# Graph attention with 12 heads on one core: moving three projection jobs and two steps of the copy order

## The chip, the cores and the metric

The kernel runs on one core of a Trainium2 chip. The metric is the device time of one execution in microseconds. The kernel before takes 793.01 us, the median of three runs (791.02 to 793.13 us).

## The reference

The reference takes 32 graphs of 256 nodes with 384 features each, and for each graph a dense matrix of edge weights of which few are not zero. It computes attention with 12 heads of width 32, masked by the edges, and normalises the sum of input and attention:

```python
q, k, v = heads(x @ Wq + bq), heads(x @ Wk + bk), heads(x @ Wv + bv)
scores = einsum('bhqd,bhkd->bhqk', q, k) / sqrt(32) + beta * adj
scores = where(adj > 0, scores, -9e15)
out = einsum('bhqk,bhkd->bhqd', softmax(scores), v)
result = layernorm(x + out)          # eps 1e-5, no scale, no shift
```

All is float32. Here B = 32 graphs (called items below), N = 256 nodes in T = 2 tiles of 128, D = 384 features in C = 3 chunks of 128, H = 12 heads in G = 3 groups of J = 4 heads.

## The kernel before

The program is written with its own semaphores, and the order of the instructions on each engine is fixed by loops. The main loop on each engine runs over the item n and in it over the head h. Below, one pass of the inner loop is called slot h, and s = 12n + h is the running number of the head.

In slot h TensorE does first T(h) (`turn`, L338): four transposes that turn the two 128x256 tiles of head h's exponentials into one bank of PSUM (two such banks, `t_bank`). Then it does the jobs that `jobs_of(n, h)` names for this slot. In slots 0, 4 and 8 it then computes the scores of the next four heads (`scores`, L325), called S here, into the four banks `s_bank`.

The jobs share two banks of PSUM, `j_bank`, taken in turn in the order of the list `ring`. They are:

- X c: three of these transpose the input of the item after the next (L279). ScalarE takes the bank as the rounded high part (L381) and VectorE then takes the rest as the low part (L445).
- Q g, K g: nine matmuls (L270) each, for group g of the next item. ScalarE takes Q (L377), VectorE takes K (L442).
- V t: nine matmuls (L267), for tile t of the next item. ScalarE takes it (L379).
- O g: the product of values and turned probabilities of group g of this item, or for g = 2 of the item before (L290). ScalarE takes it (L383).
- G g: the transpose of what O g gave (L298), taken by VectorE with the division by the row sums (L452).

A job's first matmul waits until the job two places ahead of it in `ring`, and all before that one, have been taken by both engines (`wait_taken`). T(h) waits for the exponentials of head h and for the copy of head h - 2, which has the same bank. O g waits for the copies of all four heads of its group (`wait_copied`). S waits until VectorE has read the four banks of the group before.

ScalarE does in each slot `exps(s + 2)`, two exponentials with their row sums (L366), then, in slots 1, 4, 7 and 10, the copy of the turned head out of PSUM (`copy_turned`, L390), then what it takes of the slot's jobs. VectorE computes in `maxima(s)` the masked scores and their row maxima (two instructions, L430) and copies the turned heads of the other eight slots (L462), again followed by its share of the jobs. In slot h it does `maxima(s + 3)` where h % 4 is 1 or 2, and where h % 4 is 3 it does the copy first and then `maxima(s + 3)` and `maxima(s + 4)`. GpSimd makes the bias from the edges, adds the residual and does most of the layer norm; the last item's norm is VectorE's (`norm_last`).

Each engine works strictly in the order of its program, and one item behind another: there is no barrier between items. SyncE issues the loads of x and of the edges two items ahead of their use, and the stores.

Of the kernel before, what the change touches and what calls it, by code (L numbers as in the profile page):

```python
# [31 lines left out]
def graph_attention_program(nc, x, adj, wq, bq, wk, bk, wv, bv, beta, out):  # L32
    B, N, D = x.shape
    HD = 32
    H = D // HD
    T = N // P
    C = D // P
    G = D // P
    J = P // HD
# [10 lines left out]
    def jobs_of(n, h):  # L50
        jobs = {
            0: (("O", 2, n - 1),),
            1: (("Q", 0, n + 1),),
            2: (("G", 2, n - 1), ("K", 0, n + 1)),
            3: (("V", 0, n + 1),),
            4: (("O", 0, n),),
            5: (("X", 0, n + 2), ("Q", 1, n + 1)),
            6: (("G", 0, n), ("K", 1, n + 1)),
            7: (("X", 1, n + 2), ("Q", 2, n + 1)),
            8: (("O", 1, n),),  # L60
            9: (("X", 2, n + 2), ("K", 2, n + 1)),
            10: (("G", 1, n),),
            11: (("V", 1, n + 1),),
        }.get(h, ())
        return tuple(job for job in jobs if 0 <= job[2] < B)

# [19 lines left out]
    with ctx:  # L86
# [95 lines left out]
        def wait(eng, s, value):  # L182

            if value > 0:
                eng.wait_ge(s, value)
# [7 lines left out]
        def wait_job(eng, job):  # L193
            eng.wait_ge(job_ready, place[job] + 1)

        def by_scalar(h):

            return h % 3 == 1
# [160 lines left out]
        @block.scalar  # L359
        def _(act):  # L360
            def exps(s):
                n, h = s // H, s % H
                wait(act, turned, s - NX + 1)
                for t in range(T):
                    act.wait_ge(max_ready, T * s + t + 1)
                    nc.scalar.activation(probs[:, (T * s + t) % (T * NX), :], neg_scores[:, (T * s + t) % (T * NH), :],  # L366
                                         ACT.Exp, bias=neg_max[:, n % 2, t, h:h + 1], scale=-1.0,
                                         accum_out=row_sum[:, n % 2, t, h:h + 1]).then_inc(exp_ready, 1)

            def take(job):  # L370
                kind, a, n = job
                if kind not in ACT_JOBS:
                    return
                b = j_bank[place[job] % NJ]
                wait_job(act, job)
                if kind == "Q":
                    ins = nc.scalar.activation(qk[:, n % 2, 0, a, :], b[:, 0:N], ACT.Identity, bias=qk_bias[:, 0, a:a + 1])  # L377
                elif kind == "V":
                    ins = nc.scalar.activation(v_sb[:, n % 2, a, :], b[:, 0:D], ACT.Identity)  # L379
                elif kind == "X":  # L380
                    ins = nc.scalar.activation(xt_high[:, n % 2, a, :], b[:, 0:N], ACT.Identity)  # L381
                else:
                    ins = nc.scalar.activation(heads_t[:, (G * n + a) % 2, :], b[:, 0:N], ACT.Identity)  # L383
                ins.then_inc(taken_a, 1)

            def copy_turned(s):
                act.wait_ge(turned, s + 1)
                if s >= NP:
                    wait_job(act, ("O", (s - NP) % H // J, (s - NP) // H))
                nc.scalar.activation(probs_t[:, s % NP, :, :], t_bank[s % NT][:, :].rearrange("p (k q) -> p k q", k=T),  # L390
                                     ACT.Identity).then_inc(probs_t_a, 1)

            for job in first_jobs[:C]:
                take(job)
            for n in range(3):
                if n == 0:
                    act.wait_ge(w_scaled, 2)
                else:
                    act.wait_ge(w_in[n], DMA)
                nc.scalar.activation(w_high[:, n, :, :], w_raw[:, n, :, :], ACT.Identity).then_inc(w_high_ready, 1)  # L400
            for job in first_jobs[C:]:
                take(job)
            for h in range(2):
                exps(h)
            for n in range(B):
                for h in range(H):
                    s = H * n + h
                    if s + 2 < B * H:
                        exps(s + 2)
                    if by_scalar(h):  # L410
                        copy_turned(s)
                    for job in jobs_of(n, h):
                        take(job)
            take(last_jobs[0])

        @block.vector
        def _(dve):
            def take_wait():

                dve.sem_inc(passed_v, 1)  # L420

            def maxima(s):
                n, h = s // H, s % H
                dve.wait_ge(scores_ready, s + 1)
                if h == 0:
                    dve.wait_ge(bias_ready, n + 1)
                for t in range(T):
                    wait(dve, exp_ready, T * (s - NH) + t + 1)
                    take_wait()
                    nc.vector.tensor_tensor_reduce(  # L430
                        neg_scores[:, (T * s + t) % (T * NH), :], s_bank[h % J][:, t * N:(t + 1) * N],
                        bias_sb[:, n % 2, t, :], -1.0, BIG, ALU.add, ALU.min,
                        neg_max[:, n % 2, t, h:h + 1]).then_inc(max_ready, 1)
# [24 lines left out]
            def copy_turned(s):  # L458
                dve.wait_ge(turned, s + 1)
                if s >= NP:  # L460
                    wait_job(dve, ("O", (s - NP) % H // J, (s - NP) // H))
                nc.vector.tensor_copy(probs_t[:, s % NP, :, :], t_bank[s % NT][:, :].rearrange(  # L462
                    "p (k q) -> p k q", k=T)).then_inc(probs_t_v, 1)

            def invert(n, g):

                dve.wait_ge(exp_ready, T * (H * n + J * (g + 1)))
                nc.vector.reciprocal(inv_sum[:, n % 2, :, J * g:J * (g + 1)],
                                     row_sum[:, n % 2, :, J * g:J * (g + 1)]).then_inc(inv_ready, 1)

            def edges(n):

                dve.wait_ge(adj_in[n % 2], (n // 2 + 1) * DMA)
                wait(dve, bias_ready, n)
                nc.vector.tensor_scalar(not_edge[:, :, :], adj_sb[:, n % 2, :, :], 0.0, MASKED,
                                        ALU.is_le, ALU.mult).then_inc(not_edge_ready, 1)

            def moments(n, t):
                if t == 0:
                    dve.wait_ge(y_ready, n + 1)  # L480
                nc.vector.bn_stats(stats[:, t, :], y_sb[:, t, :]).then_inc(stats_ready, 1)  # L481

            def gather_moments(n):
                wait(dve, normed, T * n)
                for t in range(T):
                    dve.wait_ge(stats_ready, T * n + t + 1)
                    take_wait()
                    nc.vector.bn_aggr(mean_var[:, t, :], stats[:, t, :]).then_inc(moments_ready, 1)  # L488

            def seed(n):  # L490
                dve.wait_ge(var_ready, n + 1)
                nc.vector.tensor_scalar(half_bits[:, :], var_eps[:, :].bitcast(I32), 1, None,
                                        ALU.logical_shift_right).then_inc(half_ready, 1)
# [61 lines left out]
            for n in range(B):  # L555
                for h in range(H):
                    s = H * n + h
                    if h % J in (1, 2) and s + 3 < B * H:
                        maxima(s + 3)
                    if not by_scalar(h):  # L560
                        copy_turned(s)
                    if h % J == 3:
                        for ahead in (s + 3, s + 4):
                            if ahead < B * H:
                                maxima(ahead)
                    if h == 0 and n + 1 < B:
                        edges(n + 1)
                    if h % J == 0:
                        if h > 0:
                            invert(n, h // J - 1)  # L570
                        elif n >= 1:
                            invert(n - 1, G - 1)
                    if h == 8 and n >= 1:
                        for t in range(T):
                            moments(n - 1, t)
                        gather_moments(n - 1)
                    if h == 9 and n >= 1:
                        seed(n - 1)
                    for job in jobs_of(n, h):
                        take(job)  # L580
# [106 lines left out]
```

## Time and profile before

| what | value |
|---|---|
| median of three runs | 793.01 us (791.02 to 793.13) |
| profiled execution | 793.13 us |
| its span | 791.3 us |
| TensorE busy | 757.2 us, 96% |
| TensorE weight loads | 631.3 us, 80% |
| VectorE busy | 613.0 us, 77% |
| ScalarE busy | 594.3 us, 75% |
| GpSimd busy | 419.8 us, 53% |

The span runs from the first to the last instruction that the profile recorded, and the remaining 1.8 us of the profiled execution lie around it. Matmuls are pipelined: a row's duration is that of one instruction from start to end, and the next one starts before it is over. What TensorE needs for a piece of work is therefore read from the start of one piece to the start of the next.

### The profile page before, as it was taken

To read this page: it belongs to the slowest core of one execution; us is meant where nothing else is said; L and a number is where in the kernel's file an instruction comes from. 1 tells how busy PE (TensorE), PEld (TensorE's weight loads), DVE (VectorE), ACT (ScalarE), POOL (GpSimd) and SP (SyncE) were. 2 spreads that over 40 slices of the span, in tenths; PEclk is the share of its full clock that TensorE was granted. 3 is DMA by queue.
4 is the path that set the end of the run, shared out by engine and by line. 5 is a ranking of instruction groups with operands and counts; after the bars stand their busy time and mean duration, and the time that the engine had idled before them with its cause. 6 is when DMAs were issued, how large, how long until landed. Compare 5 with 4: busy or idle time off the path is not lost. (4 is left out here: it accounts for less than half of the span.)

```text
span 791.3 us, 23359 instructions
## 1 busy us (share of the span) xinstructions
PE 757.2 (96%) x7296; PEld 631.3 (80%) x7296; DVE 613.0 (77%) x2391; ACT 594.3 (75%) x2020; POOL 419.8 (53%) x660
## 2 busy tenths in 40 slices
PE   4899999999999999999999989999999999999982
PEld 4788888888888888888888878888888888888861
DVE  3578777788877787877778867787877778887785
ACT  3587777777777778777778767778777778777781
POOL 2503566544566644556654456645556654556643
PEclk9999999999999999999999999999999999999995
DMA  5200111101111100111110111101111110111001
GB/s 166 68 2 2 55 55 55 55 2 55 55 55 55 55 24 33 54 55 55 55 55 2 55 55 54 55 19 38 55 54 55 55 52 5 55 55 55 22 22 40
DMA packets 28537, 37.02 MB, mean 47 GB/s; under 512 B 2560, under 2 KB 28416, under 8 KB 28416
## 3 DMA queue, kind: packets, MB, share of 16 engines
q1 hardware_dynamic: 28416, 35.53, 14.0%
q8 instruction: 61, 1.00, 0.5%
q14 instruction: 60, 0.49, 0.2%
HBM read 22.94 MB, written 12.58 MB: 45 GB/s over the span
## 5 line engine op out<-in xcount | busy, mean ns | idle before, releaser
L366 ACT ACTIVATE probs<-neg_scores,neg_max 128x256 f32<-128x256 f32 x768 | 379.7, 499 | 2.9 <-DVE neg_max L430 2.6
L430 DVE CUSTOM_DVE_ANT_0 neg_scores<-s_bank,bias_sb 128x256 f32<-128x256 f32 x768 | 283.6, 419 | 103.0 <-PE s_bank L325 100.5
L338 PE MATMUL t_bank<-ident,probs 128*128 128x128 f32 x1536 | 235.9, 276 | 4.6 <-DVE probs_t L462 2.7
L338 PEld LDWEIGHTS t_bank<-ident,probs 128*128 128x128 f32 x1536 | 176.2, 141 | 40.4 <-ACT probs L366 27.3
L462 DVE COPY probs_t<-t_bank 128x512 f32<-128x512 f32 x256 | 176.0, 687 | 21.8 <-PE t_bank L338 21.5
L366 ACT ACTIVATION_READ_ACCUMULATOR probs<-neg_scores,neg_max 128x1 f32 x768 | 146.1, 190 | 0.0
L270 PE MATMUL j_bank<-xt_high,w_high 128*128 128x256 f32 x576 | 117.5, 313 | 1.7 <-ACT w_high L400 1.7
L325 PE MATMUL s_bank<-qk 32*128 32x256 f32 x1536 | 110.4, 401 | 0.9 <-DVE neg_max L430 0.9
L648 POOL TENSOR_SCALAR o_sb<-y_sb,rstd,shift 128x384 f32<-128x384 f32 x62 | 102.6, 1660 | 9.7 <-POOL shift L643 9.7
L290 PE MATMUL j_bank<-probs_t,v_sb 128*32 128x256 f32 x1536 | 103.7, 387 | 1.6 <-DVE probs_t L462 1.3
L325 PEld LDWEIGHTS s_bank<-qk 32*128 32x128 f32 x1536 | 69.5, 184 | 42.1 <-issue 40.0
L632 POOL TENSOR_SCALAR var_eps<-mean_var 128x2 f32<-128x2 f32 x31 | 5.9, 191 | 181.1 <-DVE mean_var L488 181.1
L270 PE MATMUL j_bank<-xt_low,w_high 128*128 128x256 f32 x576 | 100.5, 283 | 0.0
L270 PE MATMUL j_bank<-xt_high,w_low 128*128 128x256 f32 x576 | 100.5, 283 | 0.0
L270 PEld LDWEIGHTS j_bank<-xt_high,w_high 128*128 128x128 f32 x576 | 81.8, 192 | 16.3 <-issue 7.5
L377 ACT ACTIVATE qk<-j_bank,qk_bias 128x256 f32<-128x256 f32 x96 | 45.4, 473 | 61.5 <-PE j_bank L270 61.5
L390 ACT ACTIVATE probs_t<-t_bank 128x512 f32<-128x512 f32 x128 | 75.6, 591 | 13.9 <-PE t_bank L338 9.8
L379 ACT ACTIVATE v_sb<-j_bank 128x384 f32<-128x384 f32 x64 | 31.4, 491 | 68.9 <-PE j_bank L267 68.9
L270 PEld LDWEIGHTS j_bank<-xt_low,w_high 128*128 128x128 f32 x576 | 82.9, 191 | 0.0
L270 PEld LDWEIGHTS j_bank<-xt_high,w_low 128*128 128x128 f32 x576 | 82.5, 190 | 0.0
L601 POOL TENSOR_SCALAR adj_beta<-adj_sb,beta_col 128x512 f32<-128x512 f32 x32 | 66.2, 2070 | 12.5 <-DMA adj_sb<-in_adj_dram 12.5
L290 PEld LDWEIGHTS j_bank<-probs_t,v_sb 128*32 128x32 f32 x1536 | 42.9, 109 | 33.3 <-issue 18.2
(53 smaller groups left out, 963.3 us busy)
## 6 DMA issues: line engine op xcount, KB each, us to landing
x_sb<-in_x_dram SPq DMA_DIRECT2D x32, 384.0 KB, 3.7
out_dram<-o_sb SPq DMA_DIRECT2D x31, 384.0 KB, 2.8
adj_sb<-in_adj_dram SPq DMA_DIRECT2D x32, 256.0 KB, 4.0
w_raw<-in_L_gnn_Wq_dram SPq DMA_DIRECT2D x1, 576.0 KB, 4.8
w_raw<-in_L_gnn_Wk_dram SPq DMA_DIRECT2D x1, 576.0 KB, 6.6
w_raw<-in_L_gnn_Wv_dram SPq DMA_DIRECT2D x1, 576.0 KB, 8.2
out_dram<-o_sb SPq DMA_DIRECT2D x2, 192.0 KB, 1.9
bv_row<-in_L_gnn_bv_dram SPq DMA_DIRECT2D x1, 192.0 KB, 4.9
```

The lines of the kernel that those rows point to most:

```text
L270: mm = pe.matmul(b[:, 0:N], wp[:, q, c, a * P:(a + 1) * P], xp[:, n % 2, c, :], start=(m == 0), stop=(m == 3 * C - 1))
L290: mm = pe.matmul(b[HD * j:HD * (j + 1), 0:N], v_sb[:, n % 2, k, h * HD:(h + 1) * HD], probs_t[:, (H * n + h) % NP, k, :], start=(k == 0), ...
L325: mm = pe.matmul(s_bank[j][:, t * N:(t + 1) * N], qk[rows, n % 2, 0, g, t * P:(t + 1) * P], qk[rows, n % 2, 1, g, :], start=True, stop=True)
L338: mm = pe.transpose(b[:, k * N + t * P:k * N + (t + 1) * P], probs[:, (T * s + t) % (T * NX), k * P:(k + 1) * P], ident[:, :])
L366: nc.scalar.activation(probs[:, (T * s + t) % (T * NX), :], neg_scores[:, (T * s + t) % (T * NH), :], ACT.Exp, bias=neg_max[:, n % 2, t, h ...
L377: ins = nc.scalar.activation(qk[:, n % 2, 0, a, :], b[:, 0:N], ACT.Identity, bias=qk_bias[:, 0, a:a + 1])
L379: ins = nc.scalar.activation(v_sb[:, n % 2, a, :], b[:, 0:D], ACT.Identity)
L390: nc.scalar.activation(probs_t[:, s % NP, :, :], t_bank[s % NT][:, :].rearrange("p (k q) -> p k q", k=T), ACT.Identity).then_inc(probs_t_a, 1)
L430: nc.vector.tensor_tensor_reduce(neg_scores[:, (T * s + t) % (T * NH), :], s_bank[h % J][:, t * N:(t + 1) * N], bias_sb[:, n % 2, t, :], - ...
L462: nc.vector.tensor_copy(probs_t[:, s % NP, :, :], t_bank[s % NT][:, :].rearrange("p (k q) -> p k q", k=T)).then_inc(probs_t_v, 1)
L601: nc.gpsimd.tensor_scalar(adj_beta[:, :, :], adj_sb[:, n % 2, :, :], 0.0, beta_col[:, 0:1], ALU.max, ALU.mult).then_inc(adj_beta_ready, 1)
L648: nc.gpsimd.tensor_scalar(o_sb[:, n % 2, t, :], y_sb[:, t, :], rstd[:, t:t + 1], shift[:, t:t + 1], ALU.mult, ALU.subtract).then_inc(norme ...
```

## The change

Three things are changed. In the table of jobs, V 1 moves from slot 11 to slot 7, X 1 and Q 2 from slot 7 to slot 9, K 2 from slot 9 to slot 10 and X 2 from slot 9 to slot 11. On ScalarE the copy of the turned head, where there is one, comes ahead of the exponentials of the slot. On VectorE, where h % 4 is 3, `maxima(s + 3)` comes ahead of the slot's copy and not behind it; where the slot has no copy on VectorE (slot 7), the order stays.

```diff
-            7: (("X", 1, n + 2), ("Q", 2, n + 1)),
+            7: (("V", 1, n + 1),),
             8: (("O", 1, n),),
-            9: (("X", 2, n + 2), ("K", 2, n + 1)),
-            10: (("G", 1, n),),
-            11: (("V", 1, n + 1),),
+            9: (("X", 1, n + 2), ("Q", 2, n + 1)),
+            10: (("G", 1, n), ("K", 2, n + 1)),
+            11: (("X", 2, n + 2),),
...
+                    if by_scalar(h):
+                        copy_turned(s)
                     if s + 2 < B * H:
                         exps(s + 2)
-                    if by_scalar(h):
-                        copy_turned(s)
...
-                    if h % J in (1, 2) and s + 3 < B * H:
+                    if h % J != 0 and s + 3 < B * H:
                         maxima(s + 3)
                     if not by_scalar(h):
                         copy_turned(s)
-                    if h % J == 3:
-                        for ahead in (s + 3, s + 4):
-                            if ahead < B * H:
-                                maxima(ahead)
+                    if h % J == 3 and s + 4 < B * H:
+                        maxima(s + 4)
```

## Rows read from the trace of the kernel before

**Rows 1.** The page: TensorE busy, and its granted clock in 40 slices.

```profile
PE 757.2 (96%) x7296; PEld 631.3 (80%) x7296; DVE 613.0 (77%) x2391; ACT 594.3 (75%) x2020; POOL 419.8 (53%) x660
PEclk9999999999999999999999999999999999999995
```

**Rows 2.** Timeline of TensorE, item 16: start us, us, engine, line, operation.

```profile
404.76 0.60 PE L338 MATMUL t_bank<-ident,probs 128*128 128x128 f32 x4
...
409.65 0.62 PE L270 MATMUL j_bank<-xt_high,w_high 128*128 128x256 f32 x3
...
410.82 0.60 PE L338 MATMUL t_bank<-ident,probs 128*128 128x128 f32 x4
...
412.83 0.60 PE L338 MATMUL t_bank<-ident,probs 128*128 128x128 f32 x4
413.36 1.07 PE L290 MATMUL j_bank<-probs_t,v_sb 128*32 128x256 f32 x16
...
415.44 0.66 PE L338 MATMUL t_bank<-ident,probs 128*128 128x128 f32 x4
...
417.21 0.60 PE L338 MATMUL t_bank<-ident,probs 128*128 128x128 f32 x4
...
419.11 0.60 PE L338 MATMUL t_bank<-ident,probs 128*128 128x128 f32 x4
...
419.90 0.59 PE L270 MATMUL j_bank<-xt_high,w_high 128*128 128x256 f32 x3
...
421.03 0.60 PE L338 MATMUL t_bank<-ident,probs 128*128 128x128 f32 x4
421.60 1.07 PE L290 MATMUL j_bank<-probs_t,v_sb 128*32 128x256 f32 x16
...
423.68 0.66 PE L338 MATMUL t_bank<-ident,probs 128*128 128x128 f32 x4
...
425.46 0.60 PE L338 MATMUL t_bank<-ident,probs 128*128 128x128 f32 x4
...
426.11 0.60 PE L338 MATMUL t_bank<-ident,probs 128*128 128x128 f32 x4
...
428.14 0.60 PE L338 MATMUL t_bank<-ident,probs 128*128 128x128 f32 x4
```

**Rows 3.** Timeline of VectorE, item 16, around the takes of K 0 and K 1.

```profile
411.02 0.48 DVE L442 TENSOR_SCALAR qk<-j_bank,qk_bias 128x256 f32<-128x256 f32 x1 [0.43 <-PE j_bank L270]
411.46 0.69 DVE L462 COPY probs_t<-t_bank 128x512 f32<-128x512 f32 x1
412.07 0.41 DVE L430 CUSTOM_DVE_ANT_0 neg_scores<-s_bank,bias_sb 128x256 f32<-128x256 f32 x1
...
412.75 0.42 DVE L430 CUSTOM_DVE_ANT_0 neg_scores<-s_bank,bias_sb 128x256 f32<-128x256 f32 x1
...
419.31 0.48 DVE L442 TENSOR_SCALAR qk<-j_bank,qk_bias 128x256 f32<-128x256 f32 x1 [0.28 <-PE j_bank L270]
```

**Rows 4.** Timeline of ScalarE, item 16, slots 1 and 4.

```profile
408.06 0.60 ACT L390 ACTIVATE probs_t<-t_bank 128x512 f32<-128x512 f32 x1 [0.27 <-PE t_bank L338]
409.13 0.47 ACT L377 ACTIVATE qk<-j_bank,qk_bias 128x256 f32<-128x256 f32 x1 [0.47 <-PE j_bank L270]
...
413.42 0.50 ACT L366 ACTIVATE probs<-neg_scores,neg_max 128x256 f32<-128x256 f32 x1
...
414.40 0.58 ACT L390 ACTIVATE probs_t<-t_bank 128x512 f32<-128x512 f32 x1
414.88 0.38 ACT L383 ACTIVATE heads_t<-j_bank 128x256 f32<-128x256 f32 x1
```

**Rows 5.** Timeline of TensorE, item 18, slot 5.

```profile
465.02 0.66 PE L279 MATMUL j_bank<-ident,x_sb 128*128 128x128 f32 x2 [2.16 <-DMA x_sb<-in_x_dram]
```

**Rows 6.** Windows: busy us (and count) of each engine, granted clock, DMA share, GB/s.

```profile
464.70:468.10 3.40, 3.08 (x15) 3.11 (x16) 1.20 (x5) 0.85 (x3) 0.61 (x1) 0.51 0.01 5
```

**Rows 7.** Timeline of TensorE in the last item, slot 4.

```profile
764.38 1.07 PE L290 MATMUL j_bank<-probs_t,v_sb 128*32 128x256 f32 x16 [0.41 <-DVE probs_t L462]
```

## The prediction

> **What bounds the kernel now.** I read the page first: TensorE is busy for 757.2 of 791.3 us, and its clock stands at the full level (2.4 GHz) in 39 of 40 slices [rows 1]. A busy share says little of pipelined matmuls, so I went on to TensorE's timeline of one item and read it from start to start. Item 16 lasts from T(0) at 404.76 to the next T(0) at 428.14, which is 23.38 us [rows 2]. TensorE's program is the same in each full item, so a slot with the same work in another place has the length that it needs without waits. Of the waits that remain, three lie in the path of the change. Q 2 in slot 7 starts at 419.90, right behind VectorE's take of K 1 (419.31 + 0.48 = 419.79) [rows 2, 3]. K 0 in slot 2 starts at 409.65, right behind ScalarE's take of Q 0 (409.13 + 0.47 = 409.60) [rows 2, 4]. So 0.05 us pass from the end of a take to the matmul that it releases. And O 1 starts 0.57 us behind T(8), where O 0 starts 0.53 us behind T(4) [rows 2]. The kernel is bound by TensorE's own order of work, with under half a microsecond of waits in an item. VectorE (77%) and ScalarE (75%) have time to spare on the whole, but each works in a fixed order, and what counts is when the one step comes that TensorE needs next.
>
> **The change, step by step.** It adds no instruction and removes none; it moves them. I call the length from T(h) to T(h+1) a slot.
>
> *The table on TensorE.* Before, slots 7 to 11 without slot 8 take 1.92 (421.03 - 419.11), 1.78 (425.46 - 423.68), 0.65 (426.11 - 425.46) and 2.03 (428.14 - 426.11), together 6.38 us. After the change slot 7 holds T and V, as slot 3 does: 412.83 - 410.82 = 2.01. Slot 9 holds T, X and Q, as slot 5 does: 417.21 - 415.44 = 1.77. Slot 10 holds T, G and K behind a Q, as slot 6 does: 419.11 - 417.21 = 1.90, K's wait for ScalarE's take of Q included. Slot 11 holds T and X; X is two transposes like G, so 0.65 as slot 10 before. Together 6.33 us [all rows 2]: 0.05 us less. O 1 now waits for K 1 (taken by 419.79 [rows 3]) and no longer for X 1, which gives back its 0.04 us. That is 0.09 us less in each of 30 items, 2.7 us in all.
>
> *K 2 in slot 10, and the copy of head 11.* This is the largest term. In slot 0 TensorE needs, for O 2, the copy of head 11, which is VectorE's. VectorE now has to take K 2 first, and K 2 is the job right ahead of T(11); and by the third edit `maxima(s + 3)` also comes ahead of that copy. From the same pattern in slots 2 and 3: VectorE starts the take of K 0 0.20 us behind the start of T(3) (411.02 - 410.82) and its next instruction 0.64 us behind it (411.46) [rows 2, 3]. Two instructions of the maxima occupy it for 0.68 us (412.07 to 412.75, from the first to the third), and the copy takes 0.69 us [rows 3]. So the copy of head 11 ends 0.64 + 0.68 + 0.69 = 2.01 us behind the start of T(11), and O 2 can start at 2.06. TensorE's own work from T(11) to O 2 is slot 11 with 0.65 and T(0) with 0.53: 1.18 us. It waits 2.06 - 1.18 = 0.88 us. K 2 is issued in items 0 to 30, so 31 times: 27.3 us. Behind this wait the score banks are no further one: S needs the second maxima, 0.68 us behind the copy [rows 3], and O alone takes about 1.0 us, half of the 2.08 from O 0 to T(5) (415.44 - 413.36). In slots 3 and 4 the same order costs nothing in a full item: from T(3) to O 0 TensorE has 413.36 - 410.82 = 2.54 us of work, against 2.06 [rows 2].
>
> *The copy ahead of the exponentials on ScalarE.* In slot 1 the copy starts at 408.06 after ScalarE had waited 0.27 us for T(1), and `exps(3)`, which ran ahead of it, is what filled the time until then. Now `exps(3)` runs behind it, and the take of Q 0 behind that. An instruction behind a copy starts 0.48 us after it (414.88 - 414.40), a pair of exponentials occupies 0.98 us (414.40 - 413.42). The take of Q 0 starts at 408.06 + 0.48 + 0.98 = 409.52 where it started at 409.13 [all rows 4]: 0.39 us later. K 0 waits for exactly this take, so TensorE loses all of it, 31 times: 12.1 us. In slot 4 the order has no such price, as the copy and the exponentials filled ScalarE without a gap up to the take of O 0 at 414.88, and do so in the other order too. In slot 7 there is no Q behind it now, and V 1's take isn't needed before slot 9. In slot 10 the exponentials for the next T(0) now stand behind the copy of head 10. T lasts 0.60 us [rows 2], so the copy starts some 0.65 us behind T(10), and with 0.48 and 0.98 behind it the exponentials are done at 2.1 to 2.2 us. TensorE gets to T(0) after slots 10 and 11, 1.90 + 0.65 = 2.55 us: they fit, by 0.3 to 0.4 us.
>
> *The loads of x.* In item 18 TensorE waited 2.16 us for a late x tile [rows 5], and its clock then stood at 0.51, the level of 1.2 GHz [rows 6]. The 15 matmuls in that window kept it busy for 3.08 us; as slot 5 of item 16 they take 1.77 us, so the clock cost 1.3 us more. The load is issued by a chain on GpSimd that doesn't know of the new waits, and both of these (0.88 + 0.39) lie ahead of slot 5, so it gains 1.27 us of time. A wait of 2.16 becomes 0.9, or more is saved if the clock stays up: 1.3 to 3.5 us, and I take 2.4, the middle.
>
> *The last item.* There TensorE has no projections as cover. O 0 already waited 0.41 us for VectorE's copy of head 3 [rows 7], and the maxima ahead of it make this 0.68 us later [rows 3]; on ScalarE a pair of exponentials (0.98 us [rows 4]) moves behind a wait. These overlap: between 0 and 1.7 us, and I take 1.2.
>
> Sum, against the profiled execution: 793.13 + 27.3 + 12.1 - 2.7 - 2.4 + 1.2 = 828.6 us. That execution lies 0.1 us above the median of the three runs.
>
> A rule of the Trainium skill speaks of a further cost. By "TensorE: Matmul & The Clock Gate", section "A second HAM failure mode: psum-queue depth-cycling", frequent short idle times between groups of matmuls, made by cycling through PSUM banks, are enough to make the clock swing between its two levels. By the rows it did not fall in the full items with their short waits, and it did fall after one of 2.16 us; the sum above has no term for it, and the first rival below has.
>
> **The rivals.** *The clock falls in every item.* The new wait at O 2 is 0.88 us and the one at K 0 is 0.39 us on top of what is there now; both are well below 2.16 us, but above what full items had. If each item got a stretch like that of rows 6, it would cost 31 x 1.3 = 40 us: 869 us. For it: nothing in between was ever seen in a full item. Against it: in the last item the clock kept its full level until the last slice [rows 1] although TensorE waits there in slot after slot [rows 7].
>
> *Only one of the two waits comes.* If VectorE gets the copy of head 11 done within the cover, the time is 828.6 - 27.3 = 801 us; if ScalarE's order turns out harmless, 816.5 us. Both would need an engine to overtake its own queue, or a release that I misread.
>
> *More of the thin covers break.* The exponentials for T(0) have 0.3 to 0.4 us of room. If I have misjudged them so that they miss it by 0.2 to 0.3 us in each item, it adds 6 to 9 us: 836 us.
>
> *Faster.* The mechanism is the room that VectorE and ScalarE have on the whole: if both the copy of head 11 (it decides at 1.18 us behind T(11), where I have 2.06) and Q 0's take come in time, only the gains are left, 2.7 us and up to 3.5 us of the load: 787 us.
>
> **How the numbers follow.** Both waits as worked out: 0.76, with its own range of 820 to 838 us. More covers break: 0.06. One of the two waits alone: 0.07. The clock: 0.06. Faster: 0.04, and nothing to be seen 0.01. I predict 829 us. The range of 811 to 844 us holds the first two cases, the lighter of the single-wait cases and a clock that falls in a third of the items, and leaves out the rest. A difference under 0.3% (2.4 us) counts as no change, about what a measurement of this kernel can tell: faster 0.04, same 0.01, slower 0.95.
>
> **What would show it.** In TensorE's timeline of a full item, O 2 starts about 1.4 us behind T(0) and not 0.53, with VectorE's copy as releaser; K 0 starts right behind Q 0's take, and that take's instruction stands behind the copy and two exponentials; K 0's slot is 0.39 us longer than the 1.90 of slot 6. Slots 7, 9, 10 and 11 take 2.01, 1.77, 1.90 and 0.65 us, and an item 24.6 us. The granted clock stays at 1.00 in full items. VectorE's order in slot 11 reads: take of K, maxima, copy, maxima. I am wrong if O 2 follows T(0) at 0.53 us, if Q 0's take starts where it did, or if the clock's row shows the half level within full items.

## The result: 829.3 us, 4.4% slower

The changed kernel takes 829.34 us, the median of four runs (827.13 to 830.32 us), beside 793.07 us for the kernel before (four runs, 791.02 to 798.00 us). The ratio is 1.044, with a 95% interval of 1.040 to 1.049. The profiled execution of the changed kernel took 827.02 us, its span is 825.2 us.

The page of the changed kernel: busy time of TensorE, and its granted clock in 40 slices.

```profile
PE 756.7 (92%) x7296; PEld 629.1 (76%) x7296; DVE 613.6 (74%) x2391; ACT 594.1 (72%) x2020; POOL 417.9 (51%) x660
PEclk9999999999999999999999999999999999999996
```

TensorE is busy for as long as before (756.7 and 757.2 us, [rows 1]); its share fell from 96 to 92% because the span grew around the same work. The granted clock is at its full level in every slice but the last, as before.

The timeline of TensorE for item 16 of the changed kernel (start us, duration us, engine, line, operation, and in brackets the idle time ahead of it with what ended it). It answers to [rows 2].

```profile
422.59 0.60 PE L338 MATMUL t_bank<-ident,probs 128*128 128x128 f32 x4
424.06 1.07 PE L290 MATMUL j_bank<-probs_t,v_sb 128*32 128x256 f32 x16 [0.86 <-DVE probs_t L462]
...
427.70 0.60 PE L338 MATMUL t_bank<-ident,probs 128*128 128x128 f32 x4
...
428.82 0.62 PE L270 MATMUL j_bank<-xt_high,w_high 128*128 128x256 f32 x3 [0.31 <-ACT qk L377]
...
429.99 0.60 PE L338 MATMUL t_bank<-ident,probs 128*128 128x128 f32 x4
...
438.28 0.60 PE L338 MATMUL t_bank<-ident,probs 128*128 128x128 f32 x4
...
440.28 0.60 PE L338 MATMUL t_bank<-ident,probs 128*128 128x128 f32 x4
...
442.89 0.66 PE L338 MATMUL t_bank<-ident,probs 128*128 128x128 f32 x4
...
444.67 0.60 PE L338 MATMUL t_bank<-ident,probs 128*128 128x128 f32 x4
...
446.56 0.60 PE L338 MATMUL t_bank<-ident,probs 128*128 128x128 f32 x4
...
447.21 0.60 PE L338 MATMUL t_bank<-ident,probs 128*128 128x128 f32 x4
448.68 0.64 PE L290 MATMUL j_bank<-probs_t,v_sb 128*32 128x256 f32 x8 [0.86 <-DVE probs_t L462]
```

The item lasts 24.62 us (447.21 - 422.59) where it lasted 23.38. O 2 starts 1.47 us behind T(0), where O 0 needs 0.53 behind T(4) without a wait: 0.94 us are lost, and the bracket names VectorE's copy. Slot 2, with K 0 in it, takes 2.29 us (429.99 - 427.70) where slot 6 took 1.90 [rows 2]: 0.39 us, released by ScalarE's take of Q 0.

Who holds the copy up stands in VectorE's timeline around slot 11 (the same columns; it answers to [rows 3]):

```profile
446.76 0.48 DVE L442 TENSOR_SCALAR qk<-j_bank,qk_bias 128x256 f32<-128x256 f32 x1 [0.81 <-PE j_bank L270]
447.16 0.41 DVE L430 CUSTOM_DVE_ANT_0 neg_scores<-s_bank,bias_sb 128x256 f32<-128x256 f32 x1
...
447.85 0.68 DVE L462 COPY probs_t<-t_bank 128x512 f32<-128x512 f32 x1
448.45 0.41 DVE L430 CUSTOM_DVE_ANT_0 neg_scores<-s_bank,bias_sb 128x256 f32<-128x256 f32 x1
```

VectorE sits idle for 0.81 us, waiting for K 2's matmuls, with the maxima standing behind it in its queue. Then come the take of K 2, the two instructions of `maxima(s + 3)` and only then the copy, which ends at 448.53. O 2 starts at 448.68.

The same for ScalarE in slot 1 (it answers to [rows 4]):

```profile
426.83 0.60 ACT L390 ACTIVATE probs_t<-t_bank 128x512 f32<-128x512 f32 x1 [1.26 <-PE t_bank L338]
427.32 0.50 ACT L366 ACTIVATE probs<-neg_scores,neg_max 128x256 f32<-128x256 f32 x1
...
428.31 0.46 ACT L377 ACTIVATE qk<-j_bank,qk_bias 128x256 f32<-128x256 f32 x1
```

ScalarE idles for 1.26 us ahead of the copy, where it idled for 0.27, and the take of Q 0 now starts 1.48 us behind the copy, where it started 1.07 us behind it.

### The profile page after: what moved, and what is told of

It reads as the page before. It is cut to its first block and busy times, and to the rows that moved or that the text cites. A ratio compares the mean times of both kernels' runs of the same rounds, so it can differ in the third digit from the quotient of the medians.

```text
span 825.2 us, 23359 instructions
## 1 busy us (share of the span) xinstructions
PE 756.7 (92%) x7296; PEld 629.1 (76%) x7296; DVE 613.6 (74%) x2391; ACT 594.1 (72%) x2020; POOL 417.9 (51%) x660
## 5 line engine op out<-in xcount | busy, mean ns | idle before, releaser
L430 DVE CUSTOM_DVE_ANT_0 neg_scores<-s_bank,bias_sb 128x256 f32<-128x256 f32 x768 | 287.9, 418 | 91.3 <-PE s_bank L325 90.5
L270 PE MATMUL j_bank<-xt_high,w_high 128*128 128x256 f32 x576 | 118.0, 314 | 11.0 <-ACT qk L377 9.2
L646 POOL TENSOR_SCALAR o_sb<-y_sb,rstd,shift 128x384 f32<-128x384 f32 x62 | 105.1, 1702 | 9.7 <-POOL shift L641 9.7
L270 PEld LDWEIGHTS j_bank<-xt_high,w_high 128*128 128x128 f32 x576 | 81.6, 192 | 27.3 <-ACT qk L377 16.4
L270 PE MATMUL j_bank<-xt_low,w_high 128*128 128x256 f32 x576 | 100.2, 282 | 0.0
L270 PE MATMUL j_bank<-xt_high,w_low 128*128 128x256 f32 x576 | 100.1, 282 | 0.0
L442 DVE TENSOR_SCALAR qk<-j_bank,qk_bias 128x256 f32<-128x256 f32 x96 | 46.4, 484 | 62.8 <-PE j_bank L270 62.8
L270 PEld LDWEIGHTS j_bank<-xt_low,w_high 128*128 128x128 f32 x576 | 82.5, 190 | 0.0
L270 PEld LDWEIGHTS j_bank<-xt_high,w_low 128*128 128x128 f32 x576 | 82.1, 189 | 0.0
L377 ACT ACTIVATE qk<-j_bank,qk_bias 128x256 f32<-128x256 f32 x96 | 44.9, 468 | 48.2 <-PE j_bank L270 48.1
```

Source lines behind the costliest of these rows:

```text
L270: mm = pe.matmul(b[:, 0:N], wp[:, q, c, a * P:(a + 1) * P], xp[:, n % 2, c, :], start=(m == 0), stop=(m == 3 * C - 1))
L430: nc.vector.tensor_tensor_reduce(neg_scores[:, (T * s + t) % (T * NH), :], s_bank[h % J][:, t * N:(t + 1) * N], bias_sb[:, n % 2, t, :], - ...
L442: ins = nc.vector.tensor_scalar(qk[:, n % 2, 1, a, :], b[:, 0:N], qk_bias[:, 1, a:a + 1], None, ALU.add)
L646: nc.gpsimd.tensor_scalar(o_sb[:, n % 2, t, :], y_sb[:, t, :], rstd[:, t:t + 1], shift[:, t:t + 1], ALU.mult, ALU.subtract).then_inc(norme ...
```

## The experiments

The theory on trial: TensorE stands where one instruction stands too far back in the fixed queue of VectorE or ScalarE, and the time lost can be worked out from that place. The change has three parts, so the first five runs do each alone and in pairs. Below, "table" is the table of jobs, "ScalarE" the copy ahead of the exponentials, "VectorE" the maxima ahead of the copy. Each was timed beside the kernel before on the same chip.

| parts of the change made | us | kernel before beside it | ratio (95%) |
|---|---|---|---|
| table | 806.92 | 792.77 | 1.019 (1.016 to 1.022) |
| ScalarE | 817.09 | 792.77 | 1.032 (1.029 to 1.035) |
| VectorE | 790.80 | 792.77 | 0.999 (0.997 to 1.000) |
| table, ScalarE | 819.98 | 792.77 | 1.036 (1.032 to 1.039) |
| table, VectorE | 816.01 | 791.90 | 1.030 (1.028 to 1.032) |
| all three | 829.34 | 793.07 | 1.044 (1.040 to 1.049) |

**The table alone.**

```diff
 # jobs_of as changed; ScalarE's and VectorE's loops as before
-            7: (("X", 1, n + 2), ("Q", 2, n + 1)),
+            7: (("V", 1, n + 1),),
...
```

> The table of jobs as after the change, both engines' orders as before. Theory (each wait is the place of one instruction in an engine's queue): the copy of head 11 stands right behind the take of K 2, without the maxima ahead of it, so O 2 waits 0.64 + 0.69 + 0.05 - 1.18 = 0.2 us instead of the 0.93 us in the changed kernel; K 0 waits as before the change. Per item 0.20 - 0.09 = 0.1 us, so about 796 to 798 us. Rival (the moved jobs themselves cost the time, whatever the orders on VectorE and ScalarE): near 829 us.

It took 806.9 us, 10 us more than the theory said. TensorE's timeline at the start of item 17 shows a second wait that I had left out:

```profile
436.90 0.60 PE L338 MATMUL t_bank<-ident,probs 128*128 128x128 f32 x4
437.72 1.07 PE L290 MATMUL j_bank<-probs_t,v_sb 128*32 128x256 f32 x16 [0.22 <-DVE probs_t L462]
439.09 1.15 PE L325 MATMUL s_bank<-qk 32*128 32x256 f32 x16 [0.30 <-DVE neg_max L430]
```

O 2 waits about as worked out: 0.82 us behind T(0) instead of 0.53, so 0.29 us. But S follows O 2 after 1.37 us, and without a wait it needs 1.00 (425.06 - 424.06 in the changed kernel). The missing 0.37 us are VectorE's: `maxima(s + 3)`, which no longer stands ahead of the copy, stands behind it, and S needs the score banks that it reads. VectorE has the same amount of work between the take of K 2 and S in either order. The order settles how much of it is waited for at O 2 and how much at S: 0.29 + 0.37 = 0.66 us with the copy first, 0.93 and nothing with `maxima(s + 3)` first.

**ScalarE's order alone.**

```diff
+                    if by_scalar(h):
+                        copy_turned(s)
                     if s + 2 < B * H:
                         exps(s + 2)
-                    if by_scalar(h):
-                        copy_turned(s)
```

> Only ScalarE's order is changed: the copy of the turned head ahead of the exponentials, with the old table. Theory: K 0 waits 0.39 to 0.40 us more in slot 2 (12 us in all). And in the old table X 1 stands in slot 7, where its take now comes behind the copy and the exponentials, at about 421.2 instead of 420.24 on the clock of item 16, so that VectorE's part of it ends near 422.0 and O 1, which waits for it, starts 0.4 to 0.5 us later than 421.60: 13 us more. About 816 to 820 us. Rival (the order on ScalarE costs only at K 0): 805 us. Rival (ScalarE's order is harmless): 793 us.

817.1 us, as the theory had it. Both waits are there. In TensorE's timeline:

```profile
424.67 0.62 PE L270 MATMUL j_bank<-xt_high,w_high 128*128 128x256 f32 x3 [0.31 <-ACT qk L377]
...
436.05 0.60 PE L338 MATMUL t_bank<-ident,probs 128*128 128x128 f32 x4
437.17 1.07 PE L290 MATMUL j_bank<-probs_t,v_sb 128*32 128x256 f32 x16 [0.52 <-ACT qk L377]
```

O 1 starts 1.12 us behind T(8), where it had 0.57 [rows 2]. The bracket names ScalarE's take of Q 2, but that is a job behind the one O 1 needs, and TensorE's bank rule asks for the job two places back, X 1. VectorE's timeline has it:

```profile
436.64 0.42 DVE L445 TENSOR_TENSOR xt_low<-j_bank,xt_high 128x256 fp32r<-128x256 f32 x1 [0.46 <-ACT xt_high L381]
```

VectorE finishes X 1 at 437.06, 0.11 us before O 1 starts, and it had waited for ScalarE's part of X 1, which stands behind the copy and the exponentials. This is a case of a releaser that the profile infers by what came last on an engine; the program decides between the two.

**VectorE's order alone.**

```diff
-                    if h % J in (1, 2) and s + 3 < B * H:
+                    if h % J != 0 and s + 3 < B * H:
                         maxima(s + 3)
...
```

> Only VectorE's order is changed: maxima(s + 3) ahead of the copy in slots 3 and 11, with the old table. Theory: the copy of head 11 then ends 0.7 us later, 1.4 us behind T(11), far inside TensorE's V 1 and T(0); no wait in a full item, only up to 0.7 us once in the last item. 793 to 794 us, the same within 0.3%. Rival (the order on VectorE costs by itself): 793 + 31 x 0.68 = 814 us.

790.8 us, no difference that can be told. In the old table slot 11 holds V 1, which VectorE doesn't take, so both orders are done in time.

**Table and ScalarE's order.** The changed kernel with VectorE's loop as before.

> The changed kernel with VectorE's order put back: table and ScalarE's order are changed. Theory: O 2 waits 0.2 us instead of 0.93, K 0 keeps its 0.40 us on top. 829.3 - 31 x 0.7 = 807 to 808 us. Here the table has V 1 in slot 7, so the wait at O 1 that the order of ScalarE makes in the old table should not be there. Rival (effects don't add, the waits hide each other): 820 us or more.

820.0 us and not 808. The miss is that of the table alone, and by about the same amount: 819.98 - 806.92 = 13.1 us is what ScalarE's order adds, near the 12.1 us worked out for K 0. So the waits at O 2, at S and at K 0 don't hide each other, and the rival's mechanism falls although its number was closer.

The parts as a whole don't simply add up, though. With the old table ScalarE's order costs 817.09 - 792.77 = 24.3 us, with the new one 13.1, as the wait at O 1 is not in this trace. The three parts alone come to 14.2 + 24.3 - 2.0 = 36.5 us and the whole change to 36.3, but that is chance: the wait at O 1 goes with the new table, and a cost of VectorE's order comes with it.

**Table and VectorE's order.** The changed kernel with ScalarE's loop as before.

> The changed kernel with ScalarE's order put back: table and VectorE's order are changed. Theory: the wait at O 2 stays at 0.93 us, the 0.40 us ahead of K 0 go. 829.3 - 31 x 0.40 = 817 us. Rival (the two waits hide each other, so that one comes back in the place of the other): over 822 us.

816.0 us, as expected. That is 9.1 us more than the table alone: with the new table VectorE's order costs 0.93 - 0.66 = 0.27 us in each of 31 items (8.4 us), with the old one nothing.

**K 2 behind T(11).** If VectorE's take of K 2 ahead of the copy is what costs, moving K 2 behind T(11) should free the copy.

```diff
 # against the changed kernel
-            10: (("G", 1, n), ("K", 2, n + 1)),
-            11: (("X", 2, n + 2),),
+            10: (("G", 1, n), ("X", 2, n + 2)),
+            11: (("K", 2, n + 1),),
```

> The changed kernel, with K 2 and X 2 exchanged: X 2 in slot 10 behind G 1, K 2 in slot 11 behind T(11). Both engines' orders are those of the changed kernel. Theory (the cost at O 2 comes from the take of K 2 that stands ahead of the copy of head 11 on VectorE, not from the order of maxima and copy): the copy of head 11 ends about 1.5 us behind T(11), TensorE now has 2.1 us of work up to O 2, and the wait at O 2 goes, with it the 0.15 us that K 2 waited for Q 2's take; 0.05 us come for X 2. The 0.40 us at K 0 stay. 829.3 - 31 x (0.93 + 0.10) = 797 to 799 us. Rival (the maxima ahead of the copy cost by themselves with the new table): the wait at O 2 stays at 0.3 us or more, 808 us or more.

It took 837.9 us beside 791.9, ratio 1.057 (1.055 to 1.060): slower than the changed kernel. I had moved one of VectorE's takes and put another in its place. VectorE's timeline:

```profile
427.68 0.42 DVE L452 TENSOR_TENSOR att<-j_bank,inv_sum 128x256 f32<-128x256 f32 x1
429.32 0.42 DVE L445 TENSOR_TENSOR xt_low<-j_bank,xt_high 128x256 fp32r<-128x256 f32 x1 [1.22 <-ACT xt_high L381]
...
430.34 0.69 DVE L462 COPY probs_t<-t_bank 128x512 f32<-128x512 f32 x1
```

And TensorE's:

```profile
431.18 1.07 PE L290 MATMUL j_bank<-probs_t,v_sb 128*32 128x256 f32 x16 [1.25 <-DVE probs_t L462]
```

X 2 is taken by both engines, one after the other. ScalarE's part stands behind the copy of head 10 and the exponentials, VectorE waits 1.22 us for it, and behind that stand the maxima and the copy. O 2 waited 1.25 us by its bracket. So the finding isn't one about K 2: X 2, too, costs TensorE time where VectorE has to wait for it ahead of the copy of head 11. The run doesn't decide against its rival, as the wait at O 2 stayed for a reason of its own.

**The same table with both engines' orders as before (v2).**

> The same table as with K 2 last, and the orders of VectorE and ScalarE as before the change. Theory: none of the new waits, and the wait of Q 2 for K 1's take (0.21 us) and of O 1 (0.04 us) are gone: 0.2 us less in each item than before the change, 786 to 788 us where the kernel before takes 792.8. Rival (TensorE's waits only move to the next place, as the loads of x have just 0.6 us of room): within 0.3% of 792.8 us.

812.5 us beside 791.9 (1.025, 1.024 to 1.027), a miss for the same reason. With ScalarE's exponentials still ahead of its copy, the idle time ahead of VectorE's part of X 2 is 1.15 us:

```profile
439.42 0.42 DVE L445 TENSOR_TENSOR xt_low<-j_bank,xt_high 128x256 fp32r<-128x256 f32 x1 [1.15 <-ACT xt_high L381]
439.76 0.68 DVE L462 COPY probs_t<-t_bank 128x512 f32<-128x512 f32 x1
```

**K 0 and K 1 alone in their slots (v3).**

```diff
 # against v2
-            2: (("G", 2, n - 1), ("K", 0, n + 1)),
-            3: (("V", 0, n + 1),),
+            2: (("K", 0, n + 1),),
+            3: (("V", 0, n + 1), ("G", 2, n - 1)),
...
-            6: (("G", 0, n), ("K", 1, n + 1)),
-            7: (("V", 1, n + 1),),
+            6: (("K", 1, n + 1),),
+            7: (("V", 1, n + 1), ("G", 0, n)),
```

> As the one before, and besides K 0 and K 1 stand alone in slots 2 and 6, with G 2 and G 0 moved one slot on, behind V 0 and V 1. Theory: K 0 and K 1 no longer wait 0.15 + 0.02 us each for the take of the Q right ahead, as the job two places back is then an older one. 0.55 us less in each item than before the change, 775 to 778 us. Rival (ScalarE's takes of V, or the loads of x with their 0.4 us of room, give it back): 782 us or more.

802.6 us beside 791.9 (1.013, 1.011 to 1.015). The level is missed as in v2, but the step from v2 is what it should be: 9.9 us, or 0.33 us in each of 30 items, against 0.34 expected for the two waits.

**VectorE takes K 2 behind the copy.** TensorE's and ScalarE's programs are the changed kernel's.

```diff
 # VectorE's loop, against the changed kernel
                     if not by_scalar(h):
                         copy_turned(s)
+                    if h == 11 and n + 1 < B:
+                        take(("K", 2, n + 1))
...
                     for job in jobs_of(n, h):
-                        take(job)
+                        if h != 10 or job[0] != "K":
+                            take(job)
```

> The changed kernel with one step moved on VectorE alone: it takes K 2 in slot 11 behind the copy of head 11, and not in slot 10 ahead of it. TensorE's and ScalarE's programs are those of the changed kernel. Theory (what costs at O 2 is the wait of VectorE's queue for K 2's matmuls, which stands ahead of the maxima and the copy): the maxima run while TensorE still works on K 2, the copy starts 0.64 us behind T(11) and ends at 1.33, O 2 starts at about 1.48 instead of 2.12, so 0.3 us of wait stay of 0.93, and at most 0.1 us at S. 829.3 - 31 x 0.6 = 810 to 812 us. Rival (the maxima ahead of the copy are the cost, not K 2's take): as they stay ahead of it, the time stays over 825 us.

817.4 us beside 793.05 (1.031). The rival falls, since the maxima are still ahead of the copy and the time is 12 us under the changed kernel's. But a third of the 18.6 us expected is missing, and in the traces half of the 0.6 us an item: O 2 starts 1.17 us behind T(0), against 1.47 in the changed kernel. TensorE's timeline, and under it VectorE's:

```profile
442.09 0.60 PE L338 MATMUL t_bank<-ident,probs 128*128 128x128 f32 x4
443.26 1.07 PE L290 MATMUL j_bank<-probs_t,v_sb 128*32 128x256 f32 x16 [0.57 <-DVE qk L442]
```

```profile
442.07 0.69 DVE L462 COPY probs_t<-t_bank 128x512 f32<-128x512 f32 x1 [0.52 <-PE t_bank L338]
442.68 0.48 DVE L442 TENSOR_SCALAR qk<-j_bank,qk_bias 128x256 f32<-128x256 f32 x1
```

The copy ends at 442.76, in time for a start at about 442.9. But O 2 writes the bank that K 2 had, two places ahead of it in `ring`, so it needs the take of K 2 as well, which ends at 443.16. With K 2 in slot 10, O 2 needs both of VectorE's steps, the take and the copy.

**SyncE's order (e7).** The kernel before, with the stores one pass later and so the loads of x issued well ahead.

```diff
-                if n >= 1:
-                    sp.wait_ge(normed, T * n)
-                    sp.dma_start(out_v[n - 1], o_sb[:, (n - 1) % 2, :, :]).then_inc(out_done[(n - 1) % 2], DMA)
+                if n >= 2:
+                    sp.wait_ge(normed, T * (n - 1))
+                    sp.dma_start(out_v[n - 2], o_sb[:, n % 2, :, :]).then_inc(out_done[n % 2], DMA)
```

> The kernel before the change with only SyncE's order changed: the store of each item is issued one pass later, behind the next item's loads, so that the loads of x no longer wait for the norm two items back and are issued a good item ahead of their use. Theory (late loads of x cost the kernel before a few microseconds in some executions, 3.5 us in the profiled one): no wait for x in the trace, 789 to 791 us, and runs closer together. Rival (the late load was one odd execution): no difference to the kernel before.

788.5 us beside 793.05 (0.994, 0.992 to 0.997), and the runs lie between 787.7 and 789.6 us, where those of the kernel before beside it lay between 790.1 and 795.9. The waits for x, first in the kernel before and then in this one, are (us in total, times, longest):

```profile
PE j_bank L279 <- DMA x_sb<-in_x_dram: 6.8, 2, 4.7
```

```profile
PE j_bank L281 <- DMA x_sb<-in_x_dram: 4.2, 1, 4.2
```

What stays is the very first load. In the trace the loads are now issued a whole item ahead (63.30 us into the span for an X 0 at 88.06). The two profiled executions differ by 4.6 us (793.13 and 788.57), of which the wait for x in item 18 and the half clock behind it are 3.5. The medians differ by 4.6 us too, so late loads probably cost the kernel before something in other executions as well, but only one of them has a trace, and this is not shown.

**A table by the rules found (v4, v5).** The new table leaves slot 11 to V 1, so that nothing which VectorE takes stands between G 1 and O 2; and no job stands two places behind a long one with only one T and one short job between. SyncE has the order of e7, the other engines that of the kernel before.

```diff
 # v5, against the kernel before; v4 has G 2 in slot 4 behind O 0
-            2: (("G", 2, n - 1), ("K", 0, n + 1)),
-            3: (("V", 0, n + 1),),
+            2: (("K", 0, n + 1),),
+            3: (("V", 0, n + 1), ("G", 2, n - 1)),
...
-            6: (("G", 0, n), ("K", 1, n + 1)),
-            7: (("X", 1, n + 2), ("Q", 2, n + 1)),
-            8: (("O", 1, n),),
+            6: (("K", 1, n + 1),),
+            7: (("Q", 2, n + 1), ("X", 1, n + 2)),
+            8: (("O", 1, n), ("G", 0, n)),
```

> A table drawn up by two rules from the runs so far: no job stands two places behind a job that has ended less than some 0.85 us earlier (take included), and nothing that VectorE must take stands between G 1 and O 2, so that slot 11 keeps V 1. K 0 and K 1 stand alone, G 2 and G 0 stand behind O 0 and O 1, Q 2 ahead of X 1 in slot 7; VectorE's and ScalarE's orders are as before the change; the loads are issued early as in the run beside it. Theory: the waits of 0.17, 0.17, 0.21 and 0.04 us are gone and none comes, 22.8 us an item, 770 to 775 us. Rival (VectorE in slots 7 to 9, where the take of X 1 holds up the copy of head 8, becomes the bound): 780 us or more.

v4 took 782.5 us beside 793.05 (0.987, 0.985 to 0.990): 1.3% faster, but 7 us above what was expected. TensorE's timeline of slots 3 and 4 shows where:

```profile
406.56 0.60 PE L340 MATMUL t_bank<-ident,probs 128*128 128x128 f32 x4
...
408.57 0.60 PE L340 MATMUL t_bank<-ident,probs 128*128 128x128 f32 x4
409.10 1.07 PE L292 MATMUL j_bank<-probs_t,v_sb 128*32 128x256 f32 x16
410.10 0.44 PE L300 MATMUL j_bank<-ident,heads_t 128*128 128x128 f32 x2
410.47 1.15 PE L327 MATMUL s_bank<-qk 32*128 32x256 f32 x16
411.54 0.66 PE L340 MATMUL t_bank<-ident,probs 128*128 128x128 f32 x4
```

Slot 4 takes 2.97 us (411.54 - 408.57) where it took 2.61 without G (415.44 - 412.83 [rows 2]): a G between O and S costs 0.36 us, and I had booked it at 0.22 as between a T and a K.

> As v4, with G 2 back from slot 4 (behind O 0) to slot 3 (behind V 0). In v4's timeline a G between O and S takes 0.31 us of TensorE from start to start (0.31 up to its first transpose, 0.11 inside, 0.20 up to S, where O alone needs 0.31 up to S), between a V and a T it takes 0.22, as a G takes between a T and a K. Theory: 0.09 us less in each of 30 items, 779 to 781 us where v4 took 782.5. Rival (O 0 then waits for ScalarE's take of V 0, which it had just met in v3): 782 us or more.

v5 took 779.2 us beside 793.2 us: ratio 0.983 (0.980 to 0.986), 1.7% faster than the kernel before and 6% faster than the changed one. In its timeline (here T(3), T(4) and T(5)) slots 3 and 4 show the step:

```profile
406.37 0.60 PE L340 MATMUL t_bank<-ident,probs 128*128 128x128 f32 x4
408.58 0.60 PE L340 MATMUL t_bank<-ident,probs 128*128 128x128 f32 x4
411.19 0.66 PE L340 MATMUL t_bank<-ident,probs 128*128 128x128 f32 x4
```

Together they take 4.82 us, in v4 4.98 (411.54 - 406.56). Behind V, G 2 costs 2.21 - 2.01 = 0.20 us, not 0.36, and slot 4 is back at 2.61: O 0 doesn't wait for the take of V 0. The step of 0.16 us is larger than the 0.09 I expected, as my reading of v4 had put G between O and S at 0.31. G 0 still stands between O 1 and S in slot 8.

## Why the prediction was right, point by point

The forecast was 829 us, the median is 829.34, and the profiled execution took 827.0 against a sum of 828.6 us. The two large terms have the mechanism that was worked out. The small ones don't all have it, and that the sum comes so close is in part luck: the term of O 2 was 1.7 us too small, those of the load and of the last item together some 2.4 us too large.

- *The table on TensorE.* Slots 7, 9, 10 and 11 were to take 2.01, 1.77, 1.90 and 0.65 us. They take 2.00, 1.78, 1.89 and 0.65. O 1 starts 0.53 us behind T(8). The 0.09 us an item are there: 23.38 + 0.93 + 0.40 - 24.62.
- *K 2 and the copy of head 11.* 0.88 us was worked out, 0.93 to 0.94 measured: 29 us for 31 times instead of 27.3. The queue itself was right to 0.04 us: the copy ends 1.97 us behind T(11) (448.53 - 446.56), where 2.01 was worked out. The error is in the release. I took 0.05 us from the end of a take to the first matmul, which is what K 0 shows, but from the copy to O it is 0.15 us (448.53 to 448.68, and 437.57 to 437.72 with the table alone). The rows of Q 2 that stand beside K 0's in the prediction did not say 0.05 either, but 0.11 us (419.79 to 419.90). The prediction's sentence that the score banks make no further wait holds for the changed kernel. It did not ask what those maxima cost with the copy first, and so the expectations for the runs without VectorE's order were 10 us too low. Of the 0.93 us, 0.66 come from the table and only 0.27 from VectorE's order, which costs nothing with the old table.
- *The copy ahead of the exponentials.* 0.39 us was worked out. The excess is 0.39 to 0.40 us, and the runs that differ in this alone are 13.1 us apart (12.1 worked out). The count of 31 was wrong, it is 30: in item 0 there is no G 2 between Q 0 and K 0, so the job two places ahead of K 0 is not Q 0. The trace of the changed kernel has the wait 30 times (`PE j_bank L270 <- ACT qk L377: 9.2, 30, 0.3`), and slot 2 of item 0 takes 1.50 us in both kernels. The expectations with 31 times 0.40 have the same slip. Thirty times 0.40 are 12.0 us; what the rest of the 13.1 us is stays open. That the order was free in slot 7 was due to V 1 in that slot: with the old table it costs 0.55 us more there, at O 1. In slot 10 the exponentials for T(0) were in time, as forecast.
- *The loads of x.* The term was -2.4 us, and the trace of the changed kernel has no wait for x but the first, so the whole 3.5 us went in the profiled execution. The room did grow as worked out. x is loaded not two items but only a few microseconds ahead of its first use: in the kernel before a load was issued at 435.00 and its X 0 started at 439.31, 4.3 us later; in the changed one it is 5.5 us (454.17 to 459.71), 1.2 us more against 1.27 worked out. But the late load was issued at 458.75 and its X 0 could start only at 465.02, 6.3 us later. So 5.5 us would not have hidden it, and that no load was that late in the changed kernel's trace is not shown to be the work of the new waits. The trace with VectorE's order alone, which has none of them, lacks the long wait too.
- *The last item.* This term had the wrong size and missed a step. From the last item's T(0) to the end of the span the kernel before takes 791.3 - 758.25 = 33.1 us, the changed one 825.2 - 791.3 = 33.9 (its T(0) is the second half of a row of eight transposes that starts at 790.89). Up to the last T (774.01 and 808.69) the changed one takes 1.6 us more. Of that 1.1 us are O 2's wait, already counted as one of 31, and some 0.5 us are left for the orders where I had 1.2. Behind the last T it takes 0.8 us less, and this is the clock, which the sum did not have: in the kernel before the granted clock was 0.50 from 775.5 to 778.0 us and the last O took 1.93 us, in the changed one it was 1.00 from 808.7 to 811.8 us and the last O took 1.07. The waits right ahead were the same in both, 1.09 and 0.88 us. Why the clock fell in the one and not yet in the other stays open.
- *The first item* shows none of K 0's 0.40 us (24.33 us against 24.39), for the reason given above: K 0 doesn't wait for Q 0 there.

**The rivals.** The clock did not fall in the full items. In the windows (busy us and count of each engine, granted clock, DMA share, GB/s) of the changed kernel:

```profile
42.00:790.00 748.00, 712.72 (x6929) 594.12 (x6928) 571.98 (x2248) 558.78 (x1911) 388.74 (x615) 1.00 0.13 42
```

For 748 us the clock stands at 1.00, with waits of 0.93 and 0.55 us (0.40 and the 0.15 of before) in each item of 24.6. The section "A second HAM failure mode: psum-queue depth-cycling" of "TensorE: Matmul & The Clock Gate" in the Trainium skill names frequent short idle times between groups of matmuls, made by cycling through PSUM banks, as what makes the clock swing. Here it did not swing. In the kernel before it fell after a single wait of 2.16 us [rows 5, 6].

One wait alone would have given 801 or 816.5 us; both waits are in the trace. The faster rival needed both to be hidden. The thin cover ahead of T(0) held.

## What to carry to other kernels

Where each engine works through a fixed queue, a moved job costs what it makes the next engine wait for: list what each engine has to do between two of the bound engine's steps, in queue order, and compare the sum with the bound engine's own work between them. A step that waits for the bound engine, put ahead of one that the bound engine waits for, is paid as far as the bound engine's own work doesn't cover it, however low the engine's busy share (VectorE was at 77%). And before one of two orders is blamed, ask what else stands in the other one: here, with the new table, two thirds of the wait came in either order, at O 2 alone or at O 2 and S.

## What the runs showed of the hardware

- From the end of the instruction that releases it to the first matmul TensorE needs 0.05 us behind ScalarE's take of a Q (K 0, and K 2 in the changed kernel: 445.34 to 445.39). Behind an instruction of VectorE it needs 0.11 us at Q 2 [rows 2, 3] and at O 1, 0.10 us at O 2 behind the late take of K 2, and 0.15 us at O 2 behind the copy. Whether the engine or the kind of matmul makes the difference these traces don't show.
- The same two transposes cost TensorE 0.20 to 0.22 us behind a V or between T and K, and 0.36 us between O and S.
